# Context attention on tiles of two sequences, one load for the gates, a later b2, and a new order of calls

### What does this kernel compute?

```python
x = x + tanh(g_xattn[0]) * L0_xattn(layernorm(x), ctx, Wq, Wk, Wv, Wo)
x = x + tanh(g_ffn[0])   * L0_ffn(layernorm(x), router, w_gate, w_up, w_down)   # 16 experts, top 4
x = x + tanh(g_xattn[1]) * L1_xattn(layernorm(x), ctx, W, b)
x = x + tanh(g_ffn[1])   * L1_ffn(layernorm(x), U1, V1, b1, U2, V2, b2)

def L1_xattn(ix, iother, W, b):          # ix, iother: 16 x 64 x 128
    ex = ix @ W.T + b
    eother = iother @ W.T + b
    align = softmax(einsum('bld,bmd->blm', ex, eother), axis=-1)
    return einsum('blm,bmd->bld', align, iother)

def L1_ffn(x, U1, V1, b1, U2, V2, b2):
    return gelu((x @ U1) @ V1 + b1) @ U2 @ V2 + b2
```

### Which lines change?

Step C's scores, mask-and-bias, softmax and context product work on a whole tile: the scores of both sequences against the keys of both, 128 x 128, with -1e30 in the two off-diagonal blocks of the table `beo` that is added to them (GpSimd fills it, ScalarE copies the diagonal blocks in). The gates come as one load with a semaphore of their own, b2 is loaded at the end of SyncE's queue, and the lists of calls of GpSimd, VectorE, ScalarE and TensorE are reordered. Cut to its core (the diff of the lists is long, and only the places spoken of are kept):

```diff
-        ctxM = sb("ctxM", [SEQ, TOKENS // SEQ, D])
+        ctxM = sb("ctxM", [P, ALL_TILES, D])
-        beo = sb("beo", [P, ALL_TILES, SEQ])
-        align = sb("align", [P, TILES, SEQ])
+        beo = sb("beo", [P, ALL_TILES, P])
+        align = sb("align", [P, TILES, P])
-        probs = sb("probs", [P, TILES, SEQ])
+        probs = sb("probs", [P, TILES, P])
-        probsT = sb("probsT", [SEQ, CT])
+        probsT = sb("probsT", [P, CT])
...
             sp.dma_start(ctxM[:], ctx_m).then_inc(s_ctxM, 16)
+            sp.dma_start(b2_rows[:], b2.partition_broadcast(P)).then_inc(s_b2, 16)
...
             nc.gpsimd.memset(neg_half[:], -0.5).then_inc(s_half, 1)
+            nc.gpsimd.memset(beo[:], MASKED).then_inc(s_masked, 1)
...
                 for t in range(SIZES[c]):
-                    ins = V.scalar_tensor_tensor(align[:, t, :], psL0[:, CT + t * SEQ:CT + (t + 1) * SEQ],
+                    ins = V.scalar_tensor_tensor(align[:, t, :], psL0[:, CT + t * P:CT + (t + 1) * P],
                                                  NORM["C"]["rstd"][:, c, t:t + 1], beo[:, FIRST[c] + t, :],
                                                  ALU.mult, ALU.add)
...
-            act.dma_start(gates_s[:, 0:2], gates[0:1, :].partition_broadcast(P)).then_inc(s_gates, 16)
-            act.dma_start(gates_s[:, 2:4], gates[1:2, :].partition_broadcast(P)).then_inc(s_gates, 16)
-            act.dma_start(b2_rows[:], b2.partition_broadcast(P)).then_inc(s_gates, 16)
+            act.dma_start(gates_s[:], gates.partition_broadcast(P)).then_inc(s_gates, 16)
...
             def gate_tanh(c):
-                act.wait_ge(s_gates, 48)
+                act.wait_ge(s_gates, 16)
...
             def beo_copy(c):
                 act.wait_ge(s_beoP, 1)
-                S.copy(beo[:].rearrange("p n m -> p (n m)"), psC[:]).then_inc(s_beo, 1)
+                act.wait_ge(s_masked, 1)
+                for s in range(2):
+                    own = slice(s * SEQ, (s + 1) * SEQ)
+                    S.copy(beo[own, :, own], psC[own, :].rearrange("p (n m) -> p n m", m=SEQ)).then_inc(s_beo, 1)
...
-                S.activation(probsT[:, 0:W[c]], psL0[0:SEQ, 0:W[c]], ACT.Copy, scale=tg[0:SEQ, 1:2]).then_inc(s_probsT, 1)
+                S.activation(probsT[:, 0:W[c]], psL0[:, 0:W[c]], ACT.Copy, scale=tg[:, 1:2]).then_inc(s_probsT, 1)
...
 # ScalarE's list, the start
             wq_copy(0)
+            kv_copy(0)
             a_q1(0)
-            kv_copy(0)
-            router_copy(0)
             kv_copy(1)
             kv_copy(2)
             kv_copy(3)
+            a_exp(0)
             gate_tanh(0)
-            a_exp(0)
             gate_copy(0)
+            router_copy(0)
             a_q1(1)
...
 # ScalarE's list, the end
             d_qT(0)
...
+            c_exp(2)
             xs_scale("D", 1)
+            load_exp(1)
             b_silu(3, 3)
-            c_exp(2)
             xn_copy("D", 1)
+            c_probsT(2)
+            load_gelu(2)
             d_gelu(0, 1)
-            c_probsT(2)
             d_gelu(1, 1)
-            load_exp(1)
+            xs_scale("D", 2)
+            xn_copy("C", 3)
             d_qT(1)
-            xn_copy("C", 3)
-            xs_scale("D", 2)
+            c_exp(3)
             xn_copy("D", 2)
-            c_exp(3)
             d_gelu(0, 2)
             c_probsT(3)
-            load_gelu(2)
             d_gelu(1, 2)
...
 # TensorE
             def c_scores(c):
                 pe.wait_ge(s_xnT["C"], c + 1)
                 for t in range(SIZES[c]):
-                    for s in range(2):
-                        at = t * P + s * SEQ
-                        tok = FIRST[c] * P + at
-                        ins = T.matmul(psL0[s * SEQ:(s + 1) * SEQ, CT + t * SEQ:CT + (t + 1) * SEQ], xnT["C"][:, at:at + SEQ],
-                                       keysT[:, tok:tok + SEQ], start=True, stop=True)
+                    tok = (FIRST[c] + t) * P
+                    ins = T.matmul(psL0[:, CT + t * P:CT + (t + 1) * P], xnT["C"][:, t * P:(t + 1) * P],
+                                   keysT[:, tok:tok + P], start=True, stop=True)
...
                 for t in range(SIZES[c]):
-                    for s in range(2):
-                        at = t * P + s * SEQ
-                        ins = T.matmul(psL0[s * SEQ:(s + 1) * SEQ, CT + t * D:CT + (t + 1) * D], probsT[:, at:at + SEQ],
-                                       ctxM[:, 2 * (FIRST[c] + t) + s, :], start=True, stop=True)
+                    ins = T.matmul(psL0[:, CT + t * D:CT + (t + 1) * D], probsT[:, t * P:(t + 1) * P],
+                                   ctxM[:, FIRST[c] + t, :], start=True, stop=True)
...
 # TensorE's list, the start
-            wq_center(0)
+            a_kv(0)
             a_q(0)
-            a_kv(0)
+            warm_start(4)
             a_kv(1)
...
 # GpSimd's list
             rstd("A", 1)
-            down_scale(1)
-            rstd("A", 2)
             score_pieces(0)
             attn_value_product(1)
             value_fold(1)
             attn_product(2)
+            down_scale(1)
             down_scale(2)
```

More of the change, by code:

```diff
@@ L751, in _ @@
             b_group_ties(1)
-            b_sum_reciprocal(0)
+            a_softmax_norm0(2)
             b_group_ranks(1)
-            a_softmax_norm0(2)
+            a_softmax_norm1(2)
             b_group_masks(1)
-            a_softmax_norm1(2)
+            a_value_product(2)
+            b_out(0)
+            b_glu(0, 1)
+            norm_stats("C", 0)
             b_mask_experts(1)
-            a_value_product(2)
+            norm_aggregate("C", 0)
             b_top_experts(1)
-            b_out(0)
+            a_value0(2)
             b_cut_top(1)
-            b_glu(0, 1)
-            a_value0(2)
             b_mark_chosen(1)
-            norm_stats("C", 0)
+            b_chosen_parts(1)
+            a_value1(2)
             b_glu(1, 1)
-            b_chosen_parts(1)
-            norm_aggregate("C", 0)
-            a_value1(2)
             a_score_product(3)
@@ L772, in _ @@
             a_out(2)
-            c_align(0)
             norm_stats("B", 2)
             b_chosen_scores(1)
-            c_max(0)
             norm_aggregate("B", 2)
             b_glu(2, 1)
+            a_scores0(3)
+            c_align(0)
+            a_scores1(3)
             b_hidden(1, 1)
-            a_scores0(3)
-            a_scores1(3)
-            b_hidden(2, 1)
[L783 to L787, removed]
+            c_max(0)
+            a_softmax_max(3)
+            b_sigmoid_denominator(2)
+            a_softmax_shift(3)
+            b_sigmoid(2)
+            b_weight_sum(1)
+            b_hidden(2, 1)
+            b_choice_scores(2)
+            b_glu(3, 1)
+            b_pair_sums(2)
+            b_sum_guard(1)
             c_sum_reciprocal(0)
[L789 to L792, removed]
+            b_group_scores(2)
             a_softmax_sum(3)
-            b_group_scores(2)
-            norm_stats("D", 0)
             b_group_beats(2)
-            norm_aggregate("D", 0)
+            a_softmax_rec(3)
             b_group_ties(2)
-            a_softmax_rec(3)
             b_group_ranks(2)
-            b_glu(0, 2)
+            a_softmax_norm0(3)
             b_group_masks(2)
             a_softmax_norm1(3)
-            b_sum_guard(1)
             b_mask_experts(2)
+            b_glu(0, 2)
+            b_top_experts(2)
             b_hidden(3, 1)
-            b_top_experts(2)
-            a_softmax_norm0(3)
-            b_sum_reciprocal(1)
             b_cut_top(2)
@@ L812, in _ @@
             b_mark_chosen(2)
-            b_glu(1, 2)
[L814 to L818, removed]
+            a_value0(3)
+            b_chosen_parts(2)
+            b_sum_reciprocal(1)
+            c_out(0)
+            a_value1(3)
+            b_out(1)
+            b_glu(1, 2)
             b_hidden(0, 2)
             a_out(3)
+            norm_stats("D", 0)
+            norm_stats("B", 3)
             b_chosen_scores(2)
-            norm_stats("B", 3)
+            norm_aggregate("D", 0)
@@ L823, in _ @@
             norm_aggregate("B", 3)
+            b_glu(2, 2)
+            b_hidden(1, 2)
+            b_weight_sum(2)
             norm_stats("C", 1)
             norm_aggregate("C", 1)
-            b_hidden(1, 2)
             b_glu(3, 2)
+            c_align(1)
             b_hidden(2, 2)
-            c_align(1)
             c_max(1)
-            b_weight_sum(2)
-            b_hidden(3, 2)
             b_sigmoid_denominator(3)
+            b_sum_guard(2)
             b_sigmoid(3)
+            b_glu(0, 3)
@@ L835, in _ @@
+            b_sum_reciprocal(2)
             b_choice_scores(3)
[L836 removed]
             b_pair_sums(3)
             b_group_scores(3)
[L839 to L840 removed]
+            b_hidden(3, 2)
             b_group_beats(3)
             b_group_ties(3)
+            c_sum_reciprocal(1)
+            b_glu(1, 3)
             b_group_ranks(3)
+            b_out(2)
             b_group_masks(3)
             b_mask_experts(3)
[L846 removed]
```

(208 more changed lines are left out.)

109 lines of the change are left out of this document (52 added, 57 removed).

### What did one profiled run look like?

The page is one execution under the profiler, slowest core; times in us unless marked ns, Lnnn a source line. Parts: engine busy times, 40 slices in busy tenths (PEclk is TensorE's granted clock), DMA queues, the critical chain, the costliest instruction groups (busy, mean ns, idle before and its releaser), DMA issues.

```text
span 118.7 us, 2021 instructions
## 1 busy us (share of the span) xinstructions
PE 105.8 (89%) x602; PEld 73.8 (62%) x602; DVE 81.8 (69%) x280; ACT 64.3 (54%) x145; POOL 48.8 (41%) x68
## 2 busy tenths in 40 slices
PE   7897927879999998889999999999999999868892
PEld 6494422353576777748679967777767777434641
DVE  0029299989979999999999879876967286306001
ACT  0544217475454757447585347775369755874430
POOL 2027079852897634966736701720040006302100
DMA  3968992000000000000000000000001000100101
GB/s 82 399 222 236 299 260 64 0 0 0 3 6 0 0 3 0 0 0 6 3 3 0 0 0 6 0 0 0 0 8 44 0 0 0 47 0 0 50 0 44
DMA packets 5435, 5.29 MB, mean 45 GB/s; under 512 B 1056, under 2 KB 4512, under 8 KB 5360
## 3 DMA queue, kind: packets, MB, share of 16 engines
q1 hardware_dynamic: 4560, 4.30, 13.0%
q10 hardware_dynamic: 864, 0.86, 2.1%
HBM read 4.63 MB, written 0.52 MB: 43 GB/s over the span
## 4 chain that ended last, share of the span: by engine, by line
PE 62%; DMA 9%; ACT 7%; POOL 7%; DVE 6%; issue 5%; ACTq 2%; POOLq 0%; DVEq 0%
PE psG L1290 12%; PE psU L1303 11%; PE psY L1340 10%; DMA b_rows<-in_b 9%; PE psL L1394 6%; PE psC L1323 4%; PE psL L1377 2%; POOL prod L252 2%; POOL prod L243 2%; PE psL L1401 2%; PE psA L1277 2%; PE psA L1265 2%; PE psG L1164 1%; PE psA L1271 1%; ACT L1046 1%
## 5 line engine op out<-in xcount | busy, mean ns | idle before, releaser
L1290 PE MATMUL psG<-xnTB,w_gate 128*128 128x256 f32 x64 | 17.2, 392 | 0.7 <-ACT gated L1024 0.7
L1303 PE MATMUL psU<-xnTB,w_up 128*128 128x256 f32 x64 | 16.9, 387 | 0.1
L1340 PE MATMUL psY<-w_down,hid 128*128 128x128 f32 x128 | 16.8, 278 | 0.0
L1340 PEld LDWEIGHTS psY<-w_down,hid 128*128 128x128 f32 x128 | 15.8, 191 | 1.1 <-issue 0.8
L622 DVE TENSOR_TENSOR glu<-gated,psU 128x512 f32<-128x512 f32 x16 | 10.9, 678 | 4.6 <-PE psU L1303 4.0
L1024 ACT ACTIVATE gated<-psG 128x512 f32<-128x512 f32 x16 | 9.6, 598 | 7.5 <-PE psG L1290 7.4
L1290 PEld LDWEIGHTS psG<-xnTB,w_gate 128*128 128x128 f32 x64 | 11.0, 190 | 3.2 <-issue 2.2
L630 DVE TENSOR_TENSOR hid<-glu,psC 128x512 f32<-128x512 f32 x16 | 10.9, 680 | 3.1 <-PE psC L1323 2.1
L295 POOL TENSOR_TENSOR rstdD<-mvD,neg_half 128x2 f32<-128x2 f32 x4 | 2.8, 701 | 24.7 <-DVE mvD L428 24.7
L252 POOL TENSOR_TENSOR prod<-attn,kv 128x1024 f32<-128x1024 f32 x4 | 9.4, 2360 | 8.3 <-DVE attn L479 8.3
L1303 PEld LDWEIGHTS psU<-xnTB,w_up 128*128 128x128 f32 x64 | 11.2, 190 | 2.4 <-issue 1.3
(11 more groups left out here) (160 smaller groups left out, 212.8 us busy)
## 6 DMA issues: line engine op xcount, KB each, us to landing
X<-in_x SPq DMA_DIRECT2D x4, 128.0 KB, 8.0
w_gate<-in_experts_in SPq DMA_DIRECT2D x1, 512.0 KB, 8.8
w_up<-in_experts_in SPq DMA_DIRECT2D x1, 512.0 KB, 10.5
w_down<-in_experts_out SPq DMA_DIRECT2D x1, 512.0 KB, 9.7
ctxM<-in_ctx_m SPq DMA_DIRECT2D x1, 512.0 KB, 6.8
out<-X SPq DMA_DIRECT2D x4, 128.0 KB, 2.0
w_kv<-in_ctx_kv ACTq DMA_DIRECT2D x1, 384.0 KB, 4.9
w_head<-in_head SPq DMA_DIRECT2D x1, 384.0 KB, 5.6
```

What stands on the lines that cost most here:

```text
L1290: ins = T.matmul(psG[:, q * W[c]:(q + 1) * W[c]], w_gate[:, pair * P:(pair + 1) * P], xnT["B"][:, 0:W[c]], start=True, stop=True)
L1303: ins = T.matmul(psU[:, q * W[c]:(q + 1) * W[c]], w_up[:, pair * P:(pair + 1) * P], xnT["B"][:, 0:W[c]], start=True, stop=True)
L1340: ins = T.matmul(psY[:, t * D:(t + 1) * D], hid[:, k % 2, q * W[c] + t * P:q * W[c] + (t + 1) * P], w_down[:, PER_STEP[c] * k + q, :], sta ...
```

### How long did it take before?

| what | value |
|---|---|
| time, median of 3 runs | 122.08 us |
| the profiled execution's own time | 120.48 us |
| its span in the trace | 118.7 us |
| TensorE matmul busy | 105.8 us (89%) |
| TensorE weight load busy | 73.8 us (62%) |
| VectorE busy | 81.8 us (69%) |
| ScalarE busy | 64.3 us (54%) |
| GpSimd busy | 48.8 us (41%) |
| the chain that ended last | TensorE 62%, DMA 9%, ScalarE 7%, GpSimd 7%, VectorE 6% |
| the DMA piece in that chain | the load of b2, 8.9% |

### What happened to the run time?

The kernel now needs 3.7% less time.

The changed kernel takes 117.34 us (median; 115.94 to 117.46) beside 121.73 us for the kernel before (120.97 to 123.1): a ratio of 0.9633, 95% interval 0.9527 to 0.9739, or 4.4 us less. The profiled executions differ by as much: spans of 114.2 and 118.7 us, 4.5 us. A ratio here leaves out executions that lie over 1.5% above the quickest of their kernel, which a median doesn't, so a ratio and two medians need not agree.

A forecast was written before the change was run, and what follows sets the result against it. It took the start and last chunk as chains across engines and the middle as TensorE's queue. Terms -1.4 - 0.4 + 0.4 + 0.4 = -1.0 us on 122.08, and 0.4 us more for closed gaps, gave 120.7 us, range 118.4 to 123.0.

The forecast's parts named there:

- The exponential behind b2: Start, first chunk's attention: loading b2 last and calling the exponential ahead of the tanh makes the chain about 1.4 us earlier.
- The middle is TensorE's queue and is shifted, not stretched: 36 to 90 us: TensorE busy 52.33 of 54 us, so nearly all the start's gain survives; reordering gains at most 1.67 us.
- The whole tiles save TensorE 0.4 us: Context products, eight matmul records to four: 0.15 us saved a chunk, 0.6 us in all; wider scores give back 0.2 us.
- One load of 1.28 us, 0.4 us of it exposed, and +0.4 us for wider rows at the end: Last chunk's chain: doubled align, maximum and exponential rows add 0.4 us; the last exponential's table load adds 0.4 us exposed.
- its other side: Full 1.28 us load twice on last chunk's chain, TensorE gaps cancelling start's gain: about 124.0 us; over 2% slower: chance 0.13.

### Why was the prediction wrong in size and right in direction?

It said 120.7 us, between 118.4 and 123.0; the kernel took 117.34 us, 4.4 us below the 121.73 beside it.

**The main cause** is the order of the calls, in two places. The first exponential no longer waits on ScalarE behind the tanh, which waited for b2: 1.4 us. And the new order shortens the middle, from the copy with which the expert step begins to the last chunk's expert output, by 1.55 us with the old half tiles (73.98 to 72.43 us) and by 2.3 to 2.6 us with whole ones (74.22 to between 71.66 and 71.90 us). No run separates the lists of the four engines. The rest of the 4.5 us between the two profiled executions is about 1.0 us in the very start.

**The exponential behind b2: right, and well sized.** Predicted -1.4 us, and that it survives. With the new loads alone and nothing else changed, the gap between the shifted scores and the exponential shrank from 1.41 to 0.04 us, and middle and end kept their length to 0.02 us; the executions at full clock took 118.77 to 119.13 us against 120.38 to 120.50 us. With the old loads and the exponential called first the kernel was as fast as the changed one (117.53 against 117.34 us, the quickest executions 115.55 and 115.94 us): the call's place is what counted.

**"The middle is TensorE's queue and is shifted, not stretched": wrong, and the step that failed.** The prediction read 52.33 busy us of 54 and took 1.67 idle us as a ceiling for what an order can give, of which it counted 0.4. But busy time isn't fixed work. The middle fell by 2.07 us, and TensorE's busy time in it by 1.92 us; its idle time stayed nearly the same, 1.80 us before and 1.65 us after. So the ceiling held for idle time, and the gain came from the busy time that the prediction took as given. Two things can be read in the traces; their shares were not isolated by a run. First, work moved into the start, where TensorE had been waiting. The product for `beo` did, and the centering of U1 nearly so (0.41 us, at 24.81 us before and at 19.23 us after); one product for the keys moved the other way. In the kernel before:

```profile
21.50 1.02 PE L1239 MATMUL psL<-eoT,wx_c 128*128 128x512 f32 x2
...
26.85 1.08 PE L1246 MATMUL psC<-eoT,w_late 128*64 128x512 f32 x4
...
29.97 1.13 PE L1239 MATMUL psL<-eoT,wx_c 128*128 128x512 f32 x2
```

In the changed kernel:

```profile
20.63 1.08 PE L1250 MATMUL psC<-eoT,w_late 128*64 128x512 f32 x4
...
27.37 1.88 PE L1243 MATMUL psL<-eoT,wx_c 128*128 128x512 f32 x4
```

By these rows some 0.6 us net left the middle (an estimate: 1.08 us go out, and the 0.3 us of the centering that lay behind 24.92 us; 1.88 - 1.13 = 0.75 us comes in). Second, some products cost less next to each other. In the kernel before, the two halves of a feed-forward product stand apart:

```profile
76.93 0.63 PE L1401 MATMUL psL<-ff,w_late 128*32 128x256 f32 x4
...
82.19 0.63 PE L1401 MATMUL psL<-ff,w_late 128*32 128x256 f32 x4
```

In the changed kernel they are called one behind the other:

```profile
82.75 0.64 PE L1401 MATMUL psL<-ff,w_late 128*32 128x256 f32 x8
```

Eight records take what four took, 0.62 us less in all. Each writes 32 partitions, a quarter of the array's columns, and the four quarters run at once. The Trainium skill, page "TensorE: Matmul & The Clock Gate", section "Part 3: Packing small matmuls — row/col tiling", says that products on different column groups run concurrently; the 0.64 us for eight beside 0.63 us for four agree. With the moved work that makes about 1.2 us by rows; where the rest comes from stays open. Two waits of the gate products for silu, 0.7 us together, are gone as well, but other waits of TensorE came in their place, as the idle time shows.

**"The whole tiles save TensorE 0.4 us": wrong sign where they stand alone.** With the tiles alone in the old order the kernel got slower, ratio 1.0087 (1.004 to 1.0134), 122.46 us, and its middle, with the clock kept up, was 0.24 us longer (74.22 us). The last chunk's context product barely moved, from 0.65 us for eight half-array records to 0.61 us for four. By these figures the half-array records ran two at a time, so half as many saved 0.04 us where the prediction had 0.15 us. And the scores, for which it gave back 0.2 us in all four chunks, grew by 0.26 us in one; first the kernel before, then the changed one:

```profile
100.67 0.45 PE L1360 MATMUL psL<-keysT,xnTC 128*64 128x64 f32 x8
```

```profile
95.93 0.71 PE L1362 MATMUL psL<-keysT,xnTC 128*128 128x128 f32 x4
```

In the new order the tiles do help: putting half tiles back cost 0.7 us by medians (118.0 against 117.34 us; the intervals of the two ratios overlap), and in the traces the middle was 0.5 to 0.8 us longer. Why the same hunk costs in one order and helps in the other was not settled.

**"One load of 1.28 us, 0.4 us of it exposed, and +0.4 us for wider rows at the end": the load was too dear, the rows were not.** Both table loads stand where the prediction saw them, but the exponential's load ran from 96.44 to 97.72 us while align and the maximum were being made, until 97.82 us, so none of it was on the path. The wider rows were well sized: align went from 0.47 to 0.61 us, the maximum from 0.29 to 0.42 us, and with the tiles alone in the old order the stretch behind the last expert output was 0.4 us longer (20.2 against 19.8 us). The new order gave that back: in the changed kernel this stretch is 0.07 us shorter than before.

**What the prediction left out.** It had no term for keys and values ahead of queries: in the changed kernel's trace the first VectorE product starts 0.99 us sooner (7.09 us, after 8.08 us in the kernel before):

```profile
8.08 1.22 DVE L243 TENSOR_TENSOR prod<-psQ,kv 128x1024 f32<-128x1024 f32 x1 [8.08 <-ACT kv L924]
```

That holds when TensorE has come to full speed by then. Where it comes later (with the new start, the four records of the first key and value product then take 1.91 us and not 1.02 us), the VectorE product started at 8.82 to 9.30 us in the four traces that show this late rise. The new start seems to bring it about more often: it has three products of zeros and not four ahead of the first centering, and of the four traces with three, three show the late rise, of the six with four, one. That is too few to prove it. With the old start put back into the changed kernel the median was 117.21 us, so in the median the new start is worth nothing. And the prediction started its sum from 122.08 us although the execution with the trace took 120.48 us. That difference was a sign that most executions lost time which that trace didn't show: in the two traces in which the granted clock fell between 24 and 30 us, of close relatives of the kernel before, the middle was 1.60 us longer for it. Last, its other side doesn't add up: two whole loads of 1.28 us on 122.08 us give 124.6 us and not 124.0.

**Did the clock make the gain?** Not between the two traces, in which it read 1.00 throughout: there the difference is 4.5 us. Between the medians it has a part. Beside the experiments, the kernel before took 120.12 to 120.50 us in the eleven executions with a mean granted clock of 1.00, and 121.31 us or more in the other 22; the changed kernel had 1.00 in all four. Against those eleven its quickest execution, 115.94 us, is still over 4 us shorter, and its median, 117.34 us, about 3 us. With eight products of zeros in the start the kernel before kept its clock in nine of ten executions and never took less than 120.0 us. What the change gains by not meeting the fall between 24 and 30 us, it seems to give back by meeting the late rise in the start more often: three of its four executions (117.23 to 117.46 us) look like that by their times, but only the fourth has a trace, so this is an inference. It rests on the same kernel with the old loads, whose trace of a 117.45 us execution shows the late rise. That medians and traces differ by nearly the same amount is then chance.

### What carries over to other kernels?

A busy share near 97% was no ceiling here for what a new order could give: ask what can move out of the full stretch into idle time ahead of it, and which neighbours run on different parts of the array at once. On an engine with a strict list, an operation that waits for a late load should stand behind whatever the critical chain needs; moving the call does what moving the load does. When the profiled execution is clearly quicker than the median, look for what the others lose before adding terms to the median.

### What did the runs show of the hardware?

TensorE's clock moved these times by as much as most of the edits did. In the kernel before with whole tiles alone, TensorE was busy 7.87 us from 12 to 24 us, with no gap longer than 2.3 us; then the granted clock had a mean of 0.72 from 24 to 30 us, and stood at 0.50, that is 1.2 GHz, in between (the third value from the right):

```profile
26.00:27.00 1.00, 1.00 (x4) 0.56 (x2) 0.90 (x5) 0.41 (x1) 0.00 (x0) 0.50 0.00 0
```

The middle was 1.60 us longer for it; with eight products of zeros more in the stretch before, the clock stayed at 1.00, 2.4 GHz. The Trainium skill, page "TensorE: Matmul & The Clock Gate", section "Part 1: The HAM clock gate (the "warmup" mystery)", says that the low clock is the default and activity releases it; the kernels with these products agree. Neither busy time nor gaps of that stretch foretell the fall by themselves: the kernel before with the new loads and the new start lost its clock too (0.72 from 24 to 30 us) with 9.01 us busy and no gap over 0.9 us from 14 us on, and the kernel before, unchanged, fell in 22 of 33 executions and kept its clock in the other eleven.

The rise at the start is not seen in the granted-clock column: it reads 1.00 from 4 to 8 us in the run with the loads and the new start, where four records took 1.91 us that take 1.02 us at full speed. There the length of one known shape tells the level, not the column.
